# Reordering the opening of an attention and expert kernel: projections, zeroed key buffers, distance bins and an expert factor

**Profile.** The page is one execution under the profiler, slowest core; times in us unless marked ns, Lnnn a source line. Parts: engine busy times, 40 slices in busy tenths (PEclk is TensorE's granted clock), DMA queues, the critical chain, the costliest instruction groups (busy, mean ns, idle before and its releaser), DMA issues.

```text
span 227.1 us, 6212 instructions
## 1 busy us (share of the span) xinstructions
PE 185.7 (82%) x2516; PEld 141.8 (62%) x2517; DVE 168.4 (74%) x400; ACT 112.7 (50%) x225; POOL 67.0 (29%) x65
## 2 busy tenths in 40 slices
PE   2375986732999999999999799999555899999961
PEld 1243563622878887777887565866454257999961
DVE  6688979999377777778776708677998582877573
ACT  3454984402344448446644769886400263788100
POOL 7339397992000002110401122017950500000000
PEclk9999999695899999999999979999959999999998
DMA  5993560017655989760000000000000000000006
GB/s 140 285 246 96 159 221 0 26 35 225 198 156 171 226 227 379 284 204 28 3 3 3 0 3 1 1 4 0 0 0 0 3 0 0 3 1 3 1 3 185
DMA packets 25925, 20.00 MB, mean 88 GB/s; under 512 B 8596, under 2 KB 22183, under 8 KB 25896
## 3 DMA queue, kind: packets, MB, share of 16 engines
q1 hardware_dynamic: 24936, 19.14, 29.3%
q10 hardware_dynamic: 960, 0.46, 0.8%
HBM read 17.24 MB, written 1.31 MB: 82 GB/s over the span
## 4 chain that ended last, share of the span: by engine, by line
PE 59%; DVE 16%; SPq 9%; issue 6%; ACT 4%; DMA 3%; DVEq 1%; ACTq 0%
PE pair L1097 8%; PE pair L1111 7%; PE pair L1228 6%; PE pair L1124 6%; PE pair L1136 6%; PE pair L1179 6%; PE pair L1332 4%; PE pair L1316 3%; SPq L281 3%; PE pair L1150 2%; DMA BB<-bins_dram 2%; PE pair L1298 2%; PE pair L1342 2%; SPq L308 2%; DVE w_eo L706 2%
## 5 line engine op out<-in xcount | busy, mean ns | idle before, releaser
L599 ACT ACTIVATE PT<-pair 128x512 f32<-128x512 f32 x32 | 17.7, 595 | 23.6 <-PE pair L1124 23.6
L594 ACT ACTIVATE PR<-PR 128x1024 f32<-128x1024 f32 x16 | 16.9, 1055 | 24.8 <-DVE PR L801 24.8
L1124 PE MATMUL pair<-ident,PR 128*128 128x128 f32 x128 | 19.1, 299 | 11.1 <-ACT PR L594 11.1
L1097 PEld LDWEIGHTS pair<-BD,OH 128*128 128x128 bf16 x768 | 25.9, 100 | 1.7 <-issue 0.9
L1097 PE MATMUL pair<-BD,OH 128*128 128x64 bf16 x768 | 26.4, 196 | 0.4 <-issue 0.2
L1124 PEld LDWEIGHTS pair<-ident,PR 128*128 128x128 f32 x128 | 16.4, 156 | 13.1 <-ACT PR L594 12.0
L373 POOL TENSOR_TENSOR rstd<-vare,half_neg 128x4 f32<-128x4 f32 x8 | 8.6, 1080 | 49.8 <-DVE vare L746 46.2
L1228 PE MATMUL pair<-w_go,SG 128*128 128x128 f32 x128 | 16.7, 294 | 5.6 <-issue 5.6
L1111 PE MATMUL pair<-KD,QT 64*64 64x256 f32 x256 | 21.0, 401 | 0.1
L861 DVE SCALAR_TENSOR_TENSOR SG<-GE,GR 128x512 f32<-128x512 f32 x16 | 17.2, 1098 | 4.6 <-ACT GR L620 3.9
L1228 PEld LDWEIGHTS pair<-w_go,SG 128*128 128x128 f32 x128 | 16.4, 210 | 6.2 <-issue 6.2
(11 more groups left out here) (199 smaller groups left out, 373.1 us busy)
## 6 DMA issues: line engine op xcount, KB each, us to landing
BB<-bins_dram SPq DMA_DIRECT2D x16, 512.0 KB, 5.1
w_ei<-in_L_ffn_exp_wi_dram SPq DMA_DIRECT2D x8, 256.0 KB, 4.8
w_eo<-in_L_ffn_exp_wo_dram SPq DMA_DIRECT2D x8, 256.0 KB, 5.8
w_ei<-in_fside_BxSx_dram SPq DMA_DIRECT2D x8, 192.0 KB, 5.5
X<-in_x_dram SPq DMA_DIRECT2D x4, 256.0 KB, 6.4
KD<-KT SPq DMA_DIRECT2D x32, 32.0 KB, 2.2
out_dram<-X SPq DMA_DIRECT2D x4, 256.0 KB, 2.9
XN<-in_ctx_dram SPq DMA_DIRECT2D x3, 256.0 KB, 6.1
```

The source lines that it names most:

```text
L594: nc.scalar.activation(PR[:, t % 2], PR[:, t % 2], ACT.Exp).then_inc(exp_done, 1)
L599: nc.scalar.activation(PT[:, t % 2, 4 * half:4 * half + 4, :].rearrange("p c n -> p (c n)"), PTP[half][:, :], ACT.Copy).then_inc(pt_ev, 1)
L1097: mm(o, OH[:, t % 2, i * P:(i + 1) * P], BD[:, s], start=(i8_ == 0 and s == 0), stop=False, skip_group_check=True)
L1124: last = tr(PTP[half][:, c * P:(c + 1) * P], PR[:, t % 2, 2 * cc:2 * cc + 2, :].rearrange("p h k -> p (h k)"), ident[:, :])
```

**Starting point.**

| what | us |
|---|---|
| median of 3 runs (lowest, highest) | 228.57 (228.16, 230.04) |
| the profiled execution | 228.86 |
| its span, first to last instruction | 227.1 |
| PE busy in the span | 185.7 (82%) |
| DVE busy | 168.4 (74%) |
| ACT busy | 112.7 (50%) |
| POOL busy | 67.0 (29%) |

**Reference program.**

```python
x = x + xattn(layernorm(x), ctx, ctx, positions)      # 16 heads of 8
#   scores = Q K^T / sqrt(8) + dist_emb[bin]           # one bias per head
#   bin = clip(int(dist / 5 * 32), 0, 32)              # dist between the tokens' 3-d positions
#   out = softmax(scores) V, then Wo and bo
x = x + ffn(layernorm(x))
#   gate = selu(x @ gate_wi + gate_bi) @ gate_wo + gate_bo      # 128 -> 512 -> 128
#   two largest of the 128 logits per token; only indices 0..7 are experts
#   w = value / sum of the two values
#   out = sum over e of w_e * (selu(x @ exp_wi[e] + exp_bi[e]) @ exp_wo[e] + exp_bo[e])
```

**Change tried.** Seven edits go together. The projections of keys and values come ahead of those of `x` in PE's and ACT's lists, the second context group is loaded by ACT's queue, and the last group of `x` is transposed and projected behind the scores of the first two tiles. Two of the three key buffers are zeroed by a DMA that copies 2 KB of zeros eight times into each partition (2 MB in all), issued by SP between the bins. The bins of groups 1 to 3 are rounded in passes 0, 1 and 2 of the attention loop. `bo` is added by DVE in passes 1, 5, 9 and 13. ACT's queue stores the bins of group 1. The expert output weights are left unscaled; the factor goes into the weights of the slots (`wsl`), and the second row of `ones_row` becomes 1/`SELU_SCALE`. ACT's second layernorm of group 2 moves from pass 14 to pass 15, and `G1` is made ahead of DVE's loads of the loop counts.

```diff
+        def store_bins(eng, g):
...
+            eng.wait_ge(bins_done, g + 1)
...
             def spread_keys(g):
                 sp.wait_ge(k_ev, g + 1)
-                if g < KBUF:
-                    sp.wait_ge(pool_const, KEYS[g])
+                if g == 0:
+                    sp.wait_ge(pool_const, KEYS)
+                elif g < KBUF:
+                    sp.wait_ge(d_zero[g - 1], 16)
+            def zero_keys(a):
+                sp.wait_ge(pool_const, NOUGHT)
+                sp.dma_start(KD[:, a], nought.unsqueeze(1).broadcast_to([P, JH, GTOK])).then_inc(d_zero[a - 1], 16)
...
-            zero_keys(1)
-            zero_keys(2)
-            pool.wait_ge(d_late, 32)
-            for g in range(NG):
-                add_bo(g)
...
-            pool.wait_ge(d_ew, 16 * 2 * E)
-            for i in range(2):
-                nc.gpsimd.tensor_scalar(w_eo[:, 4 * i:4 * i + 4], w_eo[:, 4 * i:4 * i + 4], SELU_SCALE, None, ALU.mult).then_inc(eo_scaled, 1)
...
             for t in range(T):
                 nc.scalar.activation(PR[:, t % 2], PR[:, t % 2], ACT.Exp).then_inc(exp_done, 1)
+                if t == 0:
+                    evac_q(3)
+                if t == 0:
+                    store_bins(act, 1)
-                if 6 <= t < T and t % TG == 2:
+                if t in (TG + 2, 2 * TG + 2, T - 1):
                     norm2(t // TG - 1)
                     first_part(t // TG - 1)
...
             for t in range(T):
                     one_hot(t + 2)
                 if t >= 1:
                     after_attention(t - 2 if t >= 2 else None, t - 1)
-                if t == 0:
-                    negative_bins(3)
+                if t + 1 < NG:
+                    negative_bins(t + 1)
+                if t % TG == 1:
+                    add_bo(t // TG)
...
+            dve.wait_ge(g1_zero, 1)
+            pick_candidates()
             dve.wait_ge(cnt_half, 1)
             dve.wait_ge(cnt_done, 1)
             outer = dve.value_load(cnt_i[0:1, 0:1], min_val=1, max_val=P // CAND)
...
-                    nc.vector.reduce_sum(wsl[:, :], OPS[:, 0:3 * E].rearrange("p (e s) -> p e s", s=3), AX.X).then_inc(wsl_done, 1)
+                    ilink(nc.vector.reduce_sum(wsl[:, :], OPS[:, 0:3 * E].rearrange("p (e s) -> p e s", s=3), AX.X))
+                    nc.vector.tensor_scalar(wsl[:, :], wsl[:, :], SELU_SCALE, None, ALU.mult).then_inc(wsl_done, 1)
...
             logits(NG - 1)
+            expert_corrections(0)
             pe.wait_ge(f_done, 1)
...
-            expert_corrections()
+            expert_corrections(1)
```

More of the change, by code:

```diff
@@ L245, in build @@
         d_kd = [sem(f"d_kd{g}") for g in range(NG)]
+        d_zero = [sem(f"d_zero{a}") for a in range(1, KBUF)]
         def chain(eng, s, first=0):
@@ L265, in build @@
         by_turns = lambda a: a.rearrange("p (r d j) -> p r j d", r=RG, j=JH)
+        nought = x2r[:, :, :].rearrange("p t d -> p (t d)")
+        def store_bins(eng, g):
+            eng.wait_ge(bins_done, g + 1)
+            for b2 in range(2):
+                eng.dma_start(bins_dram[tiles(g), :, :, b2, :].rearrange("t j i m -> (j i) t m"), binv[b2 * L:(b2 + 1) * L, tiles(g), :]
+                              ).then_inc(d_binw[g], 16)
         block = st.enter_context(nc.Block())
@@ L422, in _ @@
             differences(1)
+            pool.wait_ge(stats_ready, 2)
+            inverse_std(1)
             distances(1)
-            for g in range(1, 3):
-                pool.wait_ge(stats_ready, g + 1)
-                inverse_std(g)
+            pool.wait_ge(stats_ready, 3)
+            inverse_std(2)
             differences(2)
@@ L446, in _ @@
             nc.gpsimd.tensor_copy(ident_bf[:, :], ident[:, :]).then_inc(pool_const, 1)
+            for d in d_zero:
+                pool.wait_ge(d, 16)
             for g in range(NG):
@@ L624, in _ @@
                         evac_n2(g + 1)
+                    if g == 0 and c == FC - 1:
+                        second_part(NG - 2)
                 if g == 1:
@@ L922, in _ @@
                 last.then_inc(g1_done, 1)
+            dve.wait_ge(g1_zero, 1)
+            pick_candidates()
+            dve.wait_ge(cnt_half, 1)
+            dve.wait_ge(cnt_done, 1)
+            outer = dve.value_load(cnt_i[0:1, 0:1], min_val=1, max_val=P // CAND)
+            inner = dve.value_load(cnt_i[0:1, 1:2], min_val=1, max_val=MAXRI)
+            OSTEPS, ISTEPS = 4, 10
+            with dve.Fori(0, outer) as ro:
+                olink, on = chain(dve, dve_outer, ro * OSTEPS)
                 dve.wait_ge(g1_done, ro + 1)
@@ L1206, in gate_correction, with expert_corrections @@
                 last.then_inc(gb_mm, 1)
-            def expert_corrections():
-                for i in range(2):
-                    pe.wait_ge(eo_scaled, i + 1)
-                    for c in range(FC // 2):
-                        last = mm(SPS[2 + i][0:1, :], neg_alpha[:, 0:1], w_eo[:, 4 * i:4 * i + 4, c, :], start=(c == 0), stop=(c == FC // 2 - 1))
-                    last.then_inc(eb_mm, 1)
+            def expert_corrections(i):
+                pe.wait_ge(d_ew, 16 * 2 * E)
+                for c in range(FC // 2):
+                    last = mm(SPS[2 + i][0:1, :], neg_alpha[:, 0:1], w_eo[:, 4 * i:4 * i + 4, c, :], start=(c == 0), stop=(c == FC // 2 - 1))
+                last.then_inc(eb_mm, 1)
             def logits(g):
```

184 lines of the change are left out of this document (90 added, 94 removed).

**Effect.** Change in run time: -5.1%.

The changed kernel took 216.69 us (median of 4 runs, 216.22 to 217.39) against 228.37 for the kernel before on the same chip: a ratio of 0.949, 95% interval 0.945 to 0.953. The forecast was 214.4, its range 210.5 to 219.5. The profiled execution took 216.22, with a span of 214.5.

What follows compares the result with a forecast made beforehand. DVE was taken to bound the loop's first passes, PE the later ones, with a selu stall at the gate's end. Gains and losses of 8.3 - 0.8 + 0.6 + 5.5 + 0.9 = 14.5 gave 214.4 us, range 210.5 to 219.5.

Steps and rivals of the forecast that it cites:

- opening, to pass 3: From the start to pass 3 of the attention loop: its first transposes move from 67.19 to 58.9 us, gain 8.3.
- `bo` in passes 5, 9 and 13: Attention loop: DVE's addition of `bo` takes 0.7 us against 0.5 of slack; loss 0.8 in all, with pass 9.
- layernorm of group 2: Pass 14: four ACT instructions, 1.64 us, no longer stand ahead of the first gate matmul's copy; gain 0.6 us.
- selu: Gate's end: without POOL's scaling DVE's last three selu instructions take 2.1 us, not 5.33; gain 5.5 us.
- head of the routing: Routing: `G1` is made while DVE's sequencer loads the loop counts; gain 0.9 us ahead of `memc`.
- The signs of being right: Roundings at most 1.5 us an instruction, pass 3 near 59, selu at most 1, no 5 us PE wait, `memc` under 3.
- the start of the loop: Pass 0: maxima and differences done before tile 2's bins arrive at 36.8 us; pass 1's transposes start at 44.4.
- The rival of a slipping opening: Opening slips on ACT and POOL: pass 0's differences end at 40.3, pass 1's transposes 3.5 later, 217.9 us; chance 0.18.
- the rounding: Opening passes on DVE: a rounding of bins takes 3.1 us, where one beside POOL's memsets and `bo` took 9.3.
- The zeros: Opening: 2.1 MB zeroing copy takes 7.3 us, in at 35.0; rivals fast zeros 211 us, chance 0.12, slow 0.04.
- tile 6: Attention loop: second copy of zeros issued at about 49 us ahead of tile 6's bins, which are wanted at 61.5.

Runs made afterwards that it cites:

- the second profile: The changed kernel unaltered, run again on another chip beside three variants: 216.72 us, ratio 0.942 to the kernel before; its profiled execution took 215.03 us.
- The quiet run: The changed kernel without POOL's coordinate differences and distances of groups 2 and 3: 215.18 us, ratio 0.936 to the kernel before.

**Why the prediction was right, and where not.**

| term | forecast | measured |
|---|---|---|
| opening, to pass 3 | +8.3 | +6.8 (+8.9 in the second profile) |
| `bo` in passes 5, 9 and 13 | -0.8 | -1.05 from pass 3 to pass 14 (-0.30 in the second profile) |
| layernorm of group 2 | +0.6 | +0.64 |
| selu | +5.5 | +5.4 (6.04 less the 0.64) |
| head of the routing | +0.9 | +0.87 |
| sum | 14.5 | 12.66 |

The signs of being right came: no rounding instruction over 0.53 us, pass 3 at 60.25 us (58.10), no selu instruction over 0.694, a wait of 0.46 us behind the third logits, `memc` 2.98 us behind the counts.

**The step that failed is the start of the loop.** I let pass 0's maxima and differences be over while DVE waited for tile 2's bins at 36.8. They ended at 40.63: keys, bins and zeros were there, but DVE wasn't. I had counted each queue's order and took DVE's instructions in the opening at their undisturbed length, though POOL's differences and distances of groups 1 to 3 now run beside them from 20 to 35 us. The quiet run shows that hold: DVE is ready for the first one-hot 2.8 us earlier (28.57 against 31.38 in the run beside it), of which the bins let 1.54 through. The lower clock took about as much: in the second profile, without the first dip, the differences of pass 0 ended at 39.1, and in the quiet run at 37.8. The rival of a slipping opening gave 40.3 for it and was right there; but it had waits in POOL's and ACT's order as the reason, where the runs show mostly held instructions, and its 217.9, 1.2 us too long, lies nearer to the result than the 214.4 of the forecast.

**A second error hid the first:** the rounding was priced at 3.1 us from the earlier trace rows, but that row was itself held by POOL's distances. Two rows of before:

```profile
36.02 0.96 POOL L390 TENSOR_TENSOR w_ei<-w_ei,w_eo 128x256 f32<-128x256 f32 x1
...
36.35 1.00 DVE L706 TENSOR_TENSOR w_eo<-w_eo,w_ei 128x256 f32<-128x256 f32 x1
```

After, with POOL idle, the same DVE instruction takes 0.52 us and the rounding 2.3, and three of them give back 2.4 us. The same mechanism lay in both numbers, with opposite signs; that the opening's gain came within 1.5 us of the 8.3 is in part luck.

**The zeros.** 7.3 us was the estimate and 10.3 the time to landing, behind other transfers. But the first copy was issued at 25.01, earlier than forecast, and SP's next spread, which waits for it, starts at 36.18, where I had 35.0; for tile 2 nothing waits in the two profiles. At tile 6 the forecast's numbers leave a margin of 1.1 us (61.5 less 49.1, 4 and 7.3), and it is about that size: its one-hot waits in none of the changed kernel's two profiles and 0.17 to 1.94 us in seven of the others, without a pass that is clearly longer for it. I hadn't looked at the queue ahead of tile 10, which costs up to 1.8 us in the variants.

**Selu, layernorm and routing** came out within 0.1 us, selu's cause by three runs: the scaling put back restores the stall, memsets don't, the factor alone in the old kernel wins 5.46 us. The way to selu's number was less right: the 5.60 us of PE's wait is not the most that can go. The wait shrinks by 5.14 us, and the 32 matmuls behind it, at a granted clock of 0.68 before and 1.00 after, by another 1.69; DVE's search, which now ends 2.61 us behind PE instead of 1.13, takes 1.48 of it. That 5.35 is left, so near to the 5.5, is luck as well. `G1` gives 0.67 of the 0.87; where the other 0.2 came from stays open. `bo` costs 1.2 us in its three passes by the difference of their lengths, more than the 0.8; shorter passes behind (5.08 us after pass 10's) return a little.

Two things stay open. One is when the clock falls: in the opening of the same kernel it did and did not, which moves pass 3 by 2.15 us, and the second profile lost 1.7 us of that behind `memc`. The other is how the opening's gain divides between the memsets and the four additions of `bo` taken from POOL: one run put the memsets back, at an earlier place, and none the four additions. No run undoes the moved projections alone.

**What to carry to other kernels.**

Price a DVE instruction from a row in which POOL was idle, and before moving one, write beside it what POOL reads in that stretch: a neighbour that reads SBUF can cost several times the instruction, one that only writes holds some kinds and not others. When a stage becomes faster, look down the queue that feeds the next ones: a lead of 8 us in SP's loads was what the old, slower loop had been living on at tile 10, and the changed one has 1.0 us and none. Removing work from an engine pays only as far as the next limit, so read the first wait that would take its place before counting the whole.

**What the runs showed of the hardware.**

- POOL memsets held a DVE one-hot (one SBUF input, bf16, 2.30 us instead of 0.74) and a conversion of 128x32 (0.92 instead of 0.18) until about their end, but not a selu instruction of two SBUF inputs (0.69). A POOL scaling held the selu (3.94). With `bo` beside the maxima, POOL's addition ran at 38.98 for 1.27 us beside DVE's differences, which read one input from PSUM, and these took their usual 1.22.
- A copy within SBUF, 2 MB from eight reads of 2 KB in each partition, landed 10.3 us after its issue (median of two) among other transfers, in slices of up to 394 GB/s.
- The granted clock in the same kernel's opening (34 to 36 us) was 0.50 in one run and 1.00 in the other.
- A DVE instruction ahead of two register loads of DVE's sequencer cost 0.67 us less than behind them.
